# Row scores in 32-query tiles of four heads, visited three times per step

**Trace summary.** One profiled execution on the slowest core, in us unless ns is written; L12 is line 12 of the kernel. 1 busy time (PEld: TensorE's weight loads), 2 busy tenths in 40 slices (PEclk: granted clock), 3 DMA queues, 4 the chain that ended last, 5 costly groups with the idle time before them and its releaser, 6 DMA issues.

```text
span 332.7 us, 5087 instructions
## 1 busy us (share of the span) xinstructions
PE 322.1 (97%) x1909; PEld 154.2 (46%) x1909; DVE 223.9 (67%) x376; ACT 162.9 (49%) x284; POOL 102.0 (31%) x137
## 2 busy tenths in 40 slices
PE   7999999998999999899999999999999999999995
PEld 2545444444554455454445445544554454434441
DVE  4679974996455765886787677767876875752114
ACT  1536278767533333664456445544655464453420
POOL 4110003848444444332223222311332232222220
PEclk9999999999999999999999999999999999999999
DMA  7951000263100000010111011101101110000003
GB/s 252 385 213 34 32 32 33 84 186 110 34 0 3 0 0 4 0 48 6 49 50 40 13 49 51 32 20 49 49 21 33 49 44 8 34 4 32 34 33 126
DMA packets 16825, 18.94 MB, mean 57 GB/s; under 512 B 3969, under 2 KB 13185, under 8 KB 16801
## 3 DMA queue, kind: packets, MB, share of 16 engines
q1 hardware_dynamic: 15984, 18.06, 16.7%
q10 hardware_dynamic: 816, 0.56, 0.5%
HBM read 13.23 MB, written 5.37 MB: 56 GB/s over the span
## 4 chain that ended last, share of the span: by engine, by line
PE 79%; DVE 10%; issue 3%; ACT 2%; DMA 2%; SPq 2%; POOL 0%; POOLq 0%; DVEq 0%; ACTq 0%
PE ps L851 16%; PE ps L882 10%; PE ps L942 10%; PE ps L909 9%; PE ps L931 9%; PE ps L785 8%; PE ps L959 6%; DVE negm L685 5%; PE ps L905 4%; PE ps L791 2%; SPq L243 2%; DMA x_sb<-x 1%; DVE xnT L715 1%; PE ps L776 1%; PE ps L868 1%
## 5 line engine op out<-in xcount | busy, mean ns | idle before, releaser
L685 DVE TENSOR_REDUCE negm<-ps 128x4 f32<-128x1024 f32 (+2 forms) x96 | 98.9, 1041 | 23.8 <-PE ps L909 23.8
L851 PE MATMUL ps<-xhl,mgu 128*128 128x512 f16 (+1 forms) x352 | 78.9, 379 | 0.0
L503 ACT ACTIVATE mgu<-ps 128x512 f32<-128x512 f32 x80 | 47.3, 597 | 43.5 <-PE ps L931 42.1
L503 ACT ACTIVATE early<-ps 128x512 f32<-128x512 f32 x80 | 47.3, 597 | 42.6 <-PE ps L931 41.2
L931 PE MATMUL ps<-raw,kstack 98*128 98x512 bf16 x160 | 59.9, 381 | 0.1
L909 PE MATMUL ps<-kstack,raw 96*128 96x256 bf16 (+3 forms) x256 | 56.2, 299 | 0.0
L882 PE MATMUL ps<-mdT,hbuf 128*128 128x512 f16 (+1 forms) x176 | 52.5, 379 | 0.0
L851 PEld LDWEIGHTS ps<-xhl,mgu 128*128 128x128 f16 (+1 forms) x352 | 34.5, 99 | 38.5 <-issue 0.6
L905 PE MATMUL ps<-maskq,identb 128*128 128x128 bf16 (+2 forms) x176 | 42.9, 244 | 1.6 <-DVE negm L685 1.3
L344 POOL TENSOR_SCALAR_AFFINE_SELECT mgu<-mgu 128x512 f32<-128x512 f32 x32 | 20.3, 635 | 65.8 <-ACT mgu L503 65.6
L344 POOL TENSOR_SCALAR_AFFINE_SELECT early<-early 128x512 f32<-128x512 f32 x32 | 20.3, 634 | 64.9 <-ACT early L503 64.7
(11 more groups left out here) (92 smaller groups left out, 305.7 us busy)
## 6 DMA issues: line engine op xcount, KB each, us to landing
raw<-q_parts SPq DMA_DIRECT2D x96, 64.0 KB, 2.3
q_parts<-hbuf SPq DMA_DIRECT2D x8, 256.0 KB, 2.3
out<-x_sb SPq DMA_DIRECT2D x8, 256.0 KB, 2.0
early<-wqT SPq DMA_DIRECT2D x1, 1024.0 KB, 7.7
x_sb<-x SPq DMA_DIRECT2D x2, 512.0 KB, 12.2
wo_sb<-woT SPq DMA_DIRECT2D x1, 1024.0 KB, 16.0
q_parts<-hbuf SPq DMA_DIRECT2D x8, 128.0 KB, 1.7
raw<-wg SPq DMA_DIRECT2D x1, 680.0 KB, 9.3
```

Source lines behind the costliest of these rows:

```text
L503: nc.scalar.activation(dst, ps[:, 4 + s % 2, :].rearrange("p (h q) -> p h q", h=GH), ACT.Exp, scale=float(HD) ** -0.5).then_inc(exp_ready, 1)
L685: nc.vector.tensor_reduce(negm[:, g % 2, heads[0]:heads[-1] + 1, t], src, axis=AX.X, op=ALU.max, negate=True).then_inc(rows_used, 1)
L851: last = nc.tensor.matmul(ps[0:rows, bank, :], w[:, c, m * P:m * P + rows], xh[:, c, t], start=c == 0 and h == 0, stop=c == DC - 1 and h == 1)
```

**Old kernel.**

| | before |
|---|---|
| median of the runs | 336.1 us |
| profiled execution: its own time / its span | 334.44 us / 332.7 us |
| TensorE matmuls: busy, instructions | 322.1 us (97%), 1909 |
| VectorE: busy, instructions | 223.9 us (67%), 376 |
| ScalarE busy | 162.9 us (49%) |
| GpSimd busy | 102.0 us (31%) |
| granted TensorE clock | 1.0 of full speed in every slice |
| chain that ended last, by engine | PE 79%, DVE 10% |

**Reference program.**

```python
q = (x @ wq_w.T + wq_b).reshape(b, t, H, HD)          # b = 2, t = 512, H = 32, HD = 16, one key/value head
scores = jnp.einsum('bqhd,bkd->bhqk', q, k1) / jnp.sqrt(jnp.float32(HD))
scores = jnp.where(causal, scores, -jnp.inf)
weights = jax.nn.softmax(scores, axis=-1)             # needs the maximum of every row (query) of every head
attn = jnp.einsum('bhqk,bkd->bqhd', weights, v1)
...
x = x + attn_layer(layernorm(x)) + octonion_ffn(layernorm(x))   # gate, up and down products, D = 512, hidden 1366
```

**Change tried.** The six units of a group become eight tiles a = 0..7, each of two sets of 32 queries (even and odd, in two banks) and 64(a+1) keys. In a set, the four heads lie in four column tiles of TensorE's array, 32 output partitions each, so one set takes four matmuls of 32 output rows. The causal mask becomes four matmuls per set with a 32-column constant `pick`. The tiles are grouped in three visits per step, after the column blocks s = 0, 3 and 6 (the second one directly ahead of the weighted sums); one semaphore count and one wait per visit. The visit v waits for the maxima of all visits before it, the turning of the maxima moves from s = 2 to s = 3, ahead of the visit there, and waits for the maxima of the step's first visit. The layout of the maxima on their way through HBM changes accordingly.

```diff
-UNITS = [(1, (0, 1, 2, 3), 2), (0, (0, 1, 2, 3), 4), (2, (0, 1), 1), (2, (2, 3), 1), (3, (0, 1), 1), (3, (2, 3), 1)]
-NU = len(UNITS)
-UNIT_AT = {0: 0, 2: 1, 3: 2, 5: 3, 7: 4, 9: 5}
+QB = 32
+NQ = T // QB
+VISITS = [[(6, 0, 0), (0, 0, 14 * QB), (5, 1, 0), (1, 1, 12 * QB)], [(4, 0, 0), (2, 0, 10 * QB)], [(7, 0, 0), (3, 1, 0)]]
+NV = len(VISITS)
+VISIT_AT = {0: 0, 3: 1, 6: 2}
...
-ROWS_AT = {10 + NU * g + n: (g, n) for g in range(EARLY) for n in range(NU)}
-MAXIMA_EARLY = {18: 0}
+ROWS_AT = {10 + 2 * (NV * g + v): (g, v) for g in range(EARLY) for v in range(NV)}
+MAXIMA_EARLY = {17: 0}
...
-DOWN_ADDED = {3 * j + a: (2 * j + b - 1, n) for j in range(NT // 2) for a, b, n in ((1, 1, 4), (3, 2, 2))}
-MAXIMA_AT = 2
+DOWN_ADDED = {3 * j + a: (2 * j + b - 1, n) for j in range(NT // 2) for a, b, n in ((1, 1, 2), (3, 2, 0))}
+MAXIMA_AT = 3
...
-                sp.dma_start(m_dram[g], mrows[:, g % 2, :]).then_inc(mrow_st[g % 2], 16)
+                sp.dma_start(m_dram[g].rearrange("h r (s q) -> (r s) h q", q=QB),
+                             mrows[:, g % 2, :].rearrange("s (h q) -> s h q", h=GH)).then_inc(mrow_st[g % 2], 16)
...
+            def maxima(g, v):
+                dve.wait_ge(rows_ready, NV * g + v + 1)
+                for a, pair, col in VISITS[v]:
+                    bank, keys = 4 * (g < EARLY) + 2 * pair, 2 * QB * (a + 1)
+                    last = nc.vector.tensor_reduce(negm[:, g % 2, 2 * a:2 * a + 2], ps[:, bank:bank + 2, col:col + keys],
+                                                   axis=AX.X, op=ALU.max, negate=True)
+                last.then_inc(rows_used, 1)
...
             for k in range(NG + 1):
-                for n in range(NU):
+                for v in range(NV):
+                    if v == 1 and k + 1 < NG:
+                        copy_maxima(k + 1)
                     if k + EARLY < NG:
-                        maxima(k + EARLY, n)
-                    if n == 1 and k + 1 < NG:
-                        copy_maxima(k + 1)
...
+                        maxima(k + EARLY, v)
+                    if v == 2 and k + EARLY < NG:
+                        split_maxima(k + EARLY)
...
+            def scores_by_row(g, v):
...
-                if g or n >= 2:
-                    pe.wait_ge(rows_used, NU * g + n - 1)
-                if g >= 1 and n == 3:
+                if g or v:
+                    pe.wait_ge(rows_used, NV * g + v)
+                if g and v == NV - 1:
                     pe.wait_ge(mt_read, g)
...
+                base = 4 * (g < EARLY)
+                for a, pair, col in VISITS[v]:
+                    end = col + 2 * QB * (a + 1)
+                    for odd in range(2):
+                        for h in range(GH):
+                            nc.tensor.matmul(ps[h * QB:(h + 1) * QB, base + 2 * pair + odd, end - (2 - odd) * QB:end], pick[:],
+                                             maskq[:, 0:(2 - odd) * QB], start=col == 0, stop=False, skip_group_check=True)
+                for a, pair, col in VISITS[v]:
+                    for odd in range(2):
+                        keys = QB * (2 * a + odd + 1)
+                        for h in range(GH):
+                            at_q = (g % SLOTS) * GW + h * T + keys - QB
+                            last = nc.tensor.matmul(ps[h * QB:(h + 1) * QB, base + 2 * pair + odd, col:col + keys], qstack[0:BANDS, at_q:at_q + QB],
+                                                    kstack[0:BANDS, (g // GB) * T:(g // GB) * T + keys],
+                                                    start=False, stop=True, skip_group_check=True)
                 last.then_inc(rows_ready, 1)
 
             def turn_maxima(g):
                 pe.wait_ge(mparts_ready, g + 1)
-                if g == NG - 1:
-                    pe.wait_ge(rows_used, NU * NG)
-                nc.tensor.transpose(ps[0:2 * GH * TT, 4 * (g + 1 < EARLY) + 3, 0:P // 2].bitcast(BF16),
+                pe.wait_ge(rows_used, min(NV * (g + 1) + 1, NV * NG))
+                if g:
+                    pe.wait_ge(mt_read, g)
+                nc.tensor.transpose(ps[0:2 * NQ, 4 * (g + 1 < EARLY) + 3, 0:P // 2].bitcast(BF16),
...
@@ -982,10 +989,10 @@
                 for s in range(NBLK):
                     if k < NG:
                         scores_by_column(k, s)
-                    if k + EARLY < NG and s in UNIT_AT:
-                        scores_by_row(k + EARLY, UNIT_AT[s])
                     if k + 1 < NG and s == MAXIMA_AT:
                         turn_maxima(k + 1)
+                    if k + EARLY < NG and s in VISIT_AT:
+                        scores_by_row(k + EARLY, VISIT_AT[s])
                     if k and s == SUMS_AT:
                         weighted_sums(k - 1)
```

More of the change, by code:

```diff
@@ L158, in build @@
         identb = sb("identb", [P, P], BF16)
[L159 to L162, removed]
+        pick = sb("pick", [P, QB], BF16)
+        maskq = sb("maskq", [P, 2 * QB], BF16)
+        negm = sb("negm", [P, 2, NQ])
+        mparts = sb("mparts", [P, 2, 2, NQ], BF16)
+        mrows = sb("mrows", [2 * NQ, 2, P], BF16)
         rden = sb("rden", [P, 2, NB])
@@ L165, in build @@
         q_dram = nc.dram_tensor("q_parts", [3, D, TOK], BF16, kind="Internal").ap()
-        m_dram = nc.dram_tensor("minus_maxima", [NG, 2 * GH * TT, P], BF16, kind="Internal").ap()
+        m_dram = nc.dram_tensor("minus_maxima", [NG, GH, 2, T], BF16, kind="Internal").ap()
         x_ld = [sem(f"x_ld{i}") for i in range(max(LOADED) + 1)]
@@ L249, in load_maxima @@
                 sp.wait_ge(mt_read, g + 1)
-                sp.dma_start(m_dram[g], mrows[:, g % 2, :]).then_inc(mrow_st[g % 2], 16)
+                sp.dma_start(m_dram[g].rearrange("h r (s q) -> (r s) h q", q=QB),
+                             mrows[:, g % 2, :].rearrange("s (h q) -> s h q", h=GH)).then_inc(mrow_st[g % 2], 16)
                 sp.wait_ge(mrow_st[g % 2], 16 * (g // 2 + 1))
-                sp.dma_start(qstack[BANDS:ROWS, (g % SLOTS) * GW:(g % SLOTS + 1) * GW],
-                             m_dram[g].rearrange("(r s) q -> r (s q)", r=2)).then_inc(mrow_ld[g % 2], 16)
+                sp.dma_start(qstack[BANDS:ROWS, (g % SLOTS) * GW:(g % SLOTS + 1) * GW].rearrange("r (h x) -> r h x", h=GH),
+                             m_dram[g].rearrange("h r x -> r h x")).then_inc(mrow_ld[g % 2], 16)
             out_t = out.rearrange("(n p) d -> p n d", p=P)
@@ L291, in _ @@
         def _(pool):
-            for m in (identf, ident16, identb, maskq):
+            for m in (identf, ident16, identb, pick, maskq):
                 nc.gpsimd.memset(m[:], 0.0).then_inc(filled, 1)
@@ L296, in _ @@
             nc.gpsimd.memset(v_sb[:, :, HD:VW], 1.0).then_inc(filled, 1)
-            pool.wait_ge(filled, 7)
+            pool.wait_ge(filled, 8)
             nc.gpsimd.memset(kstack[BANDS:ROWS, :], 1.0).then_inc(filled, 1)
-            pool.wait_ge(filled, 8)
+            pool.wait_ge(filled, 9)
             for m in (identf, ident16, identb):
@@ L302, in _ @@
                                         pattern=[[-1, P]], channel_multiplier=1).then_inc(consts, 1)
-            nc.gpsimd.affine_select(out=maskq[:], in_=maskq[:], compare_op=ALU.is_ge, fill=MASKED, base=0,
-                                    pattern=[[-1, P]], channel_multiplier=1).then_inc(consts, 1)
+            nc.gpsimd.affine_select(out=pick[:], in_=pick[:], compare_op=ALU.not_equal, fill=1.0, base=0,
+                                    pattern=[[-1, QB]], channel_multiplier=1).then_inc(consts, 1)
+            nc.gpsimd.affine_select(out=maskq[0:QB, :], in_=maskq[0:QB, :], compare_op=ALU.is_ge, fill=MASKED, base=0,
+                                    pattern=[[-1, 2 * QB]], channel_multiplier=1).then_inc(consts, 1)
             def rsqrt(t):
@@ L485, in _ @@
                     if m == MF - 1 and b == B - 1:
-                        act.wait_ge(filled, 8)
+                        act.wait_ge(filled, 9)
                         nc.scalar.activation(spare[:], ones[:, 0:1], ACT.Exp)
@@ L673, in add_output @@
                 nc.vector.tensor_tensor(x_sb[:, t, :], ps[:, bank, :], x_sb[:, t, :], ALU.add).then_inc(y_ready, 1)
[L675 to L686, removed]
+            def maxima(g, v):
[5 more added lines that the diff above has]
+                last.then_inc(rows_used, 1)
             def split_maxima(g):
-                dve.wait_ge(rows_used, NU * (g + 1))
+                dve.wait_ge(rows_used, NV * (g + 1))
                 if g >= 2:
                     dve.wait_ge(mt_ready, g - 1)
-                flat = negm[:, g % 2].rearrange("p h t -> p (h t)")
+                flat = negm[:, g % 2]
                 nc.vector.tensor_copy(mparts[:, g % 2, 0, :], flat).then_inc(m1_ready, 1)
@@ L701, in copy_maxima @@
                     dve.wait_ge(mrow_st[g % 2], 16 * (g // 2))
-                nc.vector.tensor_copy(mrows[:, g % 2, :], ps[0:2 * GH * TT, 4 * (g + 1 < EARLY) + 3, 0:P // 2].bitcast(BF16)).then_inc(mt_read, 1)
```

(42 more changed lines are left out.)

**After the run.** Run time went up by 1.6%.

The changed kernel takes 340.52 us (median of four runs, 339.53 to 341.22); the kernel before took 335.99 us beside it. The ratio is 1.016, with a 95% interval of 1.013 to 1.019: slower by 4.5 us.

The account below looks back on a forecast made before the run. TensorE was taken to bound the main loop (busy 22.86 of 23 us). To 336 us came 21: 18 idle at the turning, some 2 for VectorE, 14 x 0.1 streaming; forecast 357 us, between 345 and 371, slower 0.90.

Parts of the forecast that it names:

- The idle time: TensorE at the turning, s = 3, waiting for the first visit's reductions: 1.05 to 1.5 us per step, 18 us in 14 steps.
- The row scores and masks: TensorE's streaming in narrow tiles: 3.1 us per step against 3.0 before, 0.1 us more in each of 14 steps.
- VectorE late from the step before: VectorE sometimes still busy with the step before when the first visit ends, adding some 2 us.
- The way to the other side: Row scores at the ideal 2.2 us and half the idle time at s = 3: the two about cancel, at 334 us.

**Why the prediction was right in direction and wrong in size.**

The forecast was slower, 357 us (345 to 371); measured were 340.5 us, outside that range. The main cause of the slowdown is the wait that the forecast named: TensorE stands idle before it turns the maxima at s = 3, because that now waits until VectorE has reduced the scores of the first visit, made in the same step. The idle time is 10.9 us in 14 steps. With the four reductions cut from 2.48 to 0.89 us (the maxima taken over the first 64 keys of each tile only) and nothing else changed, the kernel took 327.98 us, 1.9% less than the kernel before (334.6 us beside it); with nearly as much VectorE work taken out at the third visit (1.3 us per step instead of 1.6) it took 340.73 us. So the mechanism was right. The size was not: three terms of the sum were mis-sized, and they account for nearly all of the difference between the 21 us forecast and the 4.5 us measured.

- **The row scores and masks: put at 3.1 us per step after against 3.0 before, no gain.** In the chain they went from 3.1 to 2.56 us. The forecast took 2.2 us for the columns, added 0.25 us for each of two more changes between full and narrow tiles, and kept the rest as a reserve for 64 tiny masks. The row that it named for a change shows 0.10 us (a column block of 0.32 instead of 0.22 us), and in the kernel after a change costs 0.11 us (0.54 instead of 0.43 us for the down product behind a visit). The weighted sums, narrow too, now follow the second visit directly and fell from 2.29 to 2.15 us; those of the last group, which follow a full-width column block, still take 2.29. The masks, 0.63 us per step, cost less than the 0.90 of the wide ones. In a step with three chunks, where before TensorE did not wait, all this is worth 0.38 us (11.41 to 11.03 us) once the wait is gone. Over the loop the steps of the run with the first visit cut short sum to 165.1 us against 171.1 before. In these 6 us the waits that the kernel before had in the loop (2.1 us, five times, for VectorE) are gone too, and 1.7 us of waits for ScalarE and 1.1 us for VectorE in the first step have come. For the row scores and masks the forecast said +1.4 us.
- **The idle time: put at 1.05 to 1.5 us per step and over 2 in the first, 18 us.** Measured were 0.57 (three chunks ahead), 1.00 (two) and 1.32 us (the first), 10.9 us. The reductions were summed one by one to 2.7 us; back to back they span 2.48. With the two hand-overs the forecast had 3.0 us; they took 0.15 (220.47 to 220.51 and 222.99 to 223.10 us), which makes 2.63. And the block behind the visit takes 0.1 us longer, which covers part of the wait. A wait that is the difference of 3.0 and 1.95 us halves when it is the difference of 2.63 and 2.06. With one more 0.43 us chunk ahead of the turning the idle time fell by just 0.43 us in the four steps concerned.
- **VectorE late from the step before: put at 2 us.** It wasn't: VectorE is idle for 0.17 to 1.45 us ahead of the first visit's reductions in each of the 14 steps.

The way to the other side that the forecast named, 334 us with the row scores at 2.2 us and half the idle time, was nearer to what happened than its main line; the row scores came to 2.56 us and the idle time to 10.9 of the 18 us. The balance of the two profiled executions, whose spans differ by 6.8 us: -6 us in the loop without the wait, +10.9 us from the wait, and about +1.6 us from TensorE's clock, which two of the four runs of the kernel after have and the forecast did not.

**What to carry to other kernels.**

When a change makes one engine wait for another's work of the same step, the price is the difference between that work and what the first engine has to do meanwhile; write both lengths down from rows, with their overlaps, since small errors in each are large in the difference. Fewer and larger visits need fewer changes between tile shapes (0.11 us each here), but they turned a pipeline with two buffers in rotation into a hand-over inside one step: work must be placed between the hand-over and its use, as the moved chunk did. And when the busy share of the bottleneck engine falls (here from 97 to 93%) while its instructions get quicker, look for a new wait that has eaten the gain.

**What the runs showed of the hardware.**

Very short matmuls in narrow tiles are cheap. A visit's 32 masks of 32 to 64 columns, each with its own weight load, take 0.32 us in the chain, 10 ns each, where one 128-column mask alone took 0.06 us. The Trainium skill, page TensorE: Matmul & The Clock Gate, section "Part 3: Packing small matmuls — row/col tiling", gives about 4 ns of issue per further tile; within a set of four tiles the trace agrees (starts 2 to 5 ns apart in the first visit of step 7), and from one set to the next it shows 16 to 19 ns, once 30, which makes the 10 ns. The same page of the Trainium skill, section "Wait — 56ns, not 53.3ns?", has a floor of about 25 ns from start to start however few the columns; across column tiles the measured 10 ns decides. The Trainium skill, page TensorEngine Tiling (Array Packing), section "Key Properties", says that changing the tiling mode drains TensorE; the trace agrees, with 0.11 us per change back to full tiles.

The idle time may cost clock on top. In the kernel after, step 0 has three waits in a row, for VectorE (L660), for ScalarE (L511) and at the turning (chain: start us, us, what):

```profile
137.18 0.70 DVE hid L660
...
139.54 0.61 ACT early L511
140.14 0.05 issue
140.19 0.39 PE ps L938
140.58 1.32 issue
...
142.30 0.83 PE ps L915 x12
143.13 0.54 PE ps L938
143.67 0.85 PE ps L885 x2
```

Behind them a down pair takes 0.85 instead of 0.43 us. The windows of the same kernel (length, PE, PEld, DVE, ACT, POOL, clock, DMA, GB/s) give the clock:

```profile
137.00:141.00 4.00, 2.49 (x69) 1.16 (x67) 2.38 (x4) 3.16 (x7) 1.75 (x2) 1.00 0.01 4
141.00:146.00 5.00, 4.10 (x60) 1.96 (x64) 2.30 (x5) 1.52 (x4) 0.64 (x1) 0.66 0.02 3
```

A mean granted clock of 0.66 over 5 us is 3.4 us at half clock, the lower of the two levels (1.2 GHz). In the 4 us ahead of it TensorE had been busy for 2.49. With the first visit cut short, without the wait at the turning, the clock stayed at 1.0 in all four runs. The two runs of the kernel after whose mean clock was 0.995 have spans of 339.5 us, the other two 337.8 and 338.1: about 1.6 us, near the half of 3.4. That the idle time causes the fall is not shown: no run here varied step 0 alone, and one of the seven runs of the kernel before that stood beside the experiments had a mean clock of 0.993 (335.81 us against their median of 334.6) without this wait.
